# One-core vision-transformer block: hidden planes handled in pairs, a second result buffer, small products side by side, warm-up products, and a new static order and bank map

## The diff under test

1. `silu`, `ab`, `big`, `ys` and `yr` handle two of the eight planes in one instruction (128x1024), and `bf` joins the two running maxima. The centre tap and the convolution write into `y` in place; `cv` is gone.
2. `h1` has two buffers, one for odd and one for even chunks. `ef` writes its result into `h1` in place of `res`, and the output is stored from there; `ln` waits for the store of two chunks ago.
3. `xb` is eight products of 256 columns in four column groups of the array (was four of 512 in two). The mix of `g` runs with 64 rows at two row positions, half of them zero weights, 256 columns each. `w2` is two products of 64 rows at two row positions, into two banks, read by two ACT instructions. `fs` is one product of 512 columns for each bank, instead of two of 256.
4. Nine products of zeros run on PE before the first data arrive.
5. `ORDER` is new in all four chunks, and banks come from a written-out list of digits, so any job can take any of the eight banks.

The diff, cut to its core:

```diff
+NWARM = 9
 ORDER = """
-za1.0 za0.0 z1.0 z0.0 ez1.0 idb.0 ez0.0 h0.0 h1.0 eh0.0 d0.0 x0.0 za0.1 eh1.0 d1.0 x1.0 xa.0 xb.0 exa.0 mwk1.0 ...
+za0.0 za1.0 z1.0 z0.0 ez1.0 ez0.0 za0.1 h0.0 h1.0 eh0.0 d0.0 x0.0 za1.1 eh1.0 d1.0 x1.0 xa.0 cen.0 xb.0 exa.0 mwk0.0 ...
...
-l0.3 fin0.1 mx.2 lr0.3 fs.2 emx.2 sc2.2 l1.3 s2.2 es2.2 nb0.3 lr1.3 ys0.2 ys1.2 yr0.2 ys2.2 yr1.2 fa0.2 ...
-yr4.2 fa3.2 ys6.2 yr5.2 fa4.2 ys7.2 yr6.2 fa5.2 nb1.3 yr7.2 fa6.2 fa7.2 ef0.2 ef1.2 ln0.3 ln1.3 am0.3 am1.3 xq0.3 ...
+l1.3 nb0.3 emx.2 lr1.3 ln0.3 sc2.2 am0.3 s2.2 fs.2 es2.2 nb1.3 ln1.3 ys0.2 ys1.2 yr0.2 ys2.2 fa0.2 yr1.2 fa1.2 ys3.2 fa2.2 yr2.2 fa3.2 am1.3 fa4.2
+xq0.3 fa5.2 yr3.2 qt0.3 xq1.3 fa6.2 fa7.2 eqt0.3 qt1.3 ef0.2 u0.3 eqt1.3 ...
...
-            own = (5, 6, 7) if job[0] in "usfq" or job == "mx" or job[:2] == "tu" else (0, 1, 2, 3, 4)
-            b = min((b for b in own if free[b] < n), key=lambda b: free[b])
+            b = int(next(digits))
...
+            pe.wait_ge(zeroed, 1)
+            for _ in range(NWARM):
+                nc.tensor.matmul(ps("z0", 0)[:, :], zerob[:, :], zerob[:, :].unsqueeze(1).to_broadcast([P, NT, P]), start=True, stop=True)
...
             def xb(it):
+                c = TILES[it] * P // 2
...
-                    for rows in (slice(0, 32), slice(32, 64)):
-                        last = nc.tensor.matmul(ps("xb", it)[rows, 0:TILES[it] * P], w("wx1", j)[:, P:160], xmix[:, j, 0:TILES[it] * P], start=(j == 0), stop=(j == 1))
+                    for q in range(4):
+                        part = q % 2
+                        last = nc.tensor.matmul(ps("xb", it)[32 * q:32 * q + 32, 0:c], w("wx1", j)[:, P:160], xmix[:, j, part * c:(part + 1) * c],
+                                                start=(j == 0), stop=(j == 1))
...
+            def mug(j, it):
+                c, rows = TILES[it] * P // 2, slice(64 * j, 64 * j + 64)
+                pe.wait_ge(*made("exb", it))
+                begin(f"mg{j}", it)
+                for part in range(2):
+                    last = nc.tensor.matmul(ps(f"mg{j}", it)[:, part * c:(part + 1) * c], wx2b_sb[rows, part, j * P:(j + 1) * P], xpb[rows, 0:c], start=True, stop=True)
...
             def w2(it):
...
-                    last = nc.tensor.matmul(ps("w2", it)[:, part * c:(part + 1) * c], (w("ww2"), ww2b)[part][:, :], wh[:, 0:c], start=True, stop=True)
+                    rows = slice(64 * part, 64 * part + 64)
+                    last = nc.tensor.matmul(ps(f"wd{part}", it)[:, 0:c], (w("ww2"), ww2b)[part][rows, :], wh[rows, 0:c], start=True, stop=True)
...
             def down_first(it):
...
-                for n in range(TILES[it]):
-                    last = nc.tensor.matmul(ps(f"f{n // 2}", it)[:, (n % 2) * D:(n % 2 + 1) * D], lessw[:, :], colsum[:, :], start=(n % 2 == 0), stop=False)
+                for half in range(halves(it)):
+                    last = nc.tensor.matmul(ps(f"f{half}", it)[:, :], lessw[:, :], colsum[:, :].unsqueeze(1).to_broadcast([P, 2, D]), start=True, stop=False)
...
             def down(m, it):
-                pe.wait_ge(*made(f"yr{m}", it))
+                pe.wait_ge(*made(f"yr{m // 2}", it))
...
             def token_norm(half, it):
                 act.wait_ge(*made(f"nb{half}", it))
-                if it and half < halves(it - 1):
-                    act.wait_ge(*made(f"ef{half}", it - 1))
+                if it >= 2:
+                    act.wait_ge(out_done[it % 2], out_of(it - 2))
...
             def to_whole(half, it):
-                    act.wait_ge(*made("ys7", it - 1))
+                    act.wait_ge(*made("ys3", it - 1))
...
-            def silu(m, it):
-                c = TILES[it] * P
-                act.wait_ge(*made(f"conv{m}", it))
-                if it:
-                    act.wait_ge(*made(f"fa{m}", it - 1))
-                nc.scalar.activation(y[:, m, 0:c], cv[:, m % 2, 0:c], ACT.Silu).then_inc(made(f"silu{m}", it)[0], 1)
+            def silu(two, it):
+                planes = y[:, 2 * two:2 * two + 2, 0:TILES[it] * P]
+                for m in (2 * two, 2 * two + 1):
+                    act.wait_ge(*made(f"conv{m}", it))
+                nc.scalar.activation(planes, planes, ACT.Silu).then_inc(made(f"silu{two}", it)[0], 1)
...
-            def larger(m, it):
+            def larger(two, it):
...
-                nc.vector.tensor_tensor(ymax[:, 0:c], ymax[:, 0:c], sizes[:, m % 2, 0:c], ALU.max).then_inc(made(f"big{m}", it)[0], 1)
+                nc.vector.tensor_tensor(tops[:, :, 0:c], tops[:, :, 0:c], sizes[:, :, 0:c], ALU.max).then_inc(made(f"big{two}", it)[0], 1)
+
+            def largest_of_two(it):
+                nc.vector.tensor_tensor(tops[:, 0, 0:c], tops[:, 0, 0:c], tops[:, 1, 0:c], ALU.max).then_inc(made("bf", it)[0], 1)
...
-            def ys(m, it):
+            def ys(two, it):
+                planes = y[:, 2 * two:2 * two + 2, 0:c]
+                nc.vector.tensor_tensor(planes, planes, S2[:, 0:c].unsqueeze(1).to_broadcast([P, 2, c]), ALU.mult).then_inc(made(f"ys{two}", it)[0], 1)
```

More of the change, by code:

```diff
@@ L40 @@
 NDX = 4
+NWARM = 9
+ZEROED = 4
 MIX = [("w", 1), ("k", 2), ("r", 0), ("v", 3), ("g", 4)]
@@ L51 @@
[L51 to L54, removed]
@@ L131 @@
 EMPTIES |= {f"u{m}": f"eu{m}" for m in range(NM)} | {f"tu{m}": f"conv{m}" for m in range(NM)}
-BEGINS = {"a0": ["a"], "yh": ["y0", "y1"], "fs": ["f0", "f1"], "za0": ["z0"], "za1": ["z1"]}
+BEGINS = {"a0": ["a"], "w2": ["wd0", "wd1"], "yh": ["y0", "y1"], "fs": ["f0", "f1"], "za0": ["z0"], "za1": ["z1"]}
+BANKS = """
+01234510341031042531034520341205313523453425324531234531627513467462746576403615204730523041672367324251374521432514765437642170265314027315
+0432165047354015420653201547354673546736065104720132540567456376347635475673645736
+"""
 def banks():
-    place = {stage: n for n, stage in enumerate(LISTED)}
-    free = {b: -1 for b in range(8)}
+    digits = iter("".join(BANKS.split()))
     held, bank, before = {}, {}, {}
-    for n, (name, it) in enumerate(LISTED):
+    for name, it in LISTED:
         for job in BEGINS.get(name, [name] if name in EMPTIES and name not in ("y0", "y1", "z0", "z1") else []):
@@ L219, in vit_block @@
         nb1 = sb("nb1", [P, NT])
-        h1 = sb("h1", [P, NT, D])
+        h1s = [sb(f"h1_{n}", [P, NT, D]) for n in range(2)]
         am1 = sb("am1", [P, NT])
@@ L334, in _ @@
                 sp.dma_start(attw_sb[:, a:b], attw[:, a:b]).then_inc(w_att, 16)
-            for j in range(2):
-                sp.dma_start(wx2b_sb[32 * j:32 * j + 32, :], wx2b).then_inc(w_att, 16)
+            sp.wait_ge(zeroed, ZEROED)
+            for q in range(4):
+                sp.dma_start(wx2b_sb[32 * q:32 * q + 32, q % 2, :], wx2b).then_inc(w_att, 16)
             load(1, 1)
@@ L347, in _ @@
                     store(int(name[-1]), it)
-            sp.wait_ge(out_done, out_of(NPC - 1))
+            for it in (NPC - 2, NPC - 1):
+                sp.wait_ge(out_done[it % 2], out_of(it))
         @block.tensor
         def _(pe):
+            pe.wait_ge(zeroed, 1)
+            for _ in range(NWARM):
+                nc.tensor.matmul(ps("z0", 0)[:, :], zerob[:, :], zerob[:, :].unsqueeze(1).to_broadcast([P, NT, P]), start=True, stop=True)
             def begin(job, it):
@@ L397, in xb @@
                 for j in range(2):
-                    for rows in (slice(0, 32), slice(32, 64)):
-                        last = nc.tensor.matmul(ps("xb", it)[rows, 0:TILES[it] * P], w("wx1", j)[:, P:160], xmix[:, j, 0:TILES[it] * P], start=(j == 0), stop=(j == 1))
+                    for q in range(4):
+                        part = q % 2
+                        last = nc.tensor.matmul(ps("xb", it)[32 * q:32 * q + 32, 0:c], w("wx1", j)[:, P:160], xmix[:, j, part * c:(part + 1) * c],
+                                                start=(j == 0), stop=(j == 1))
                 over(last, "xb", it)
             def mu(name, j, it):
-                n = dict(MIX)[name]
-                lo, src, wt = (32 * j, xpb, wx2b_sb) if n == 4 else (32 * n, xpa, w("wx2"))
-                pe.wait_ge(*made("exb" if n == 4 else "exa", it))
+                lo = 32 * dict(MIX)[name]
+                pe.wait_ge(*made("exa", it))
                 begin(f"m{name}{j}", it)
-                product(f"m{name}{j}", it, [wt[lo:lo + 32, j * P:(j + 1) * P]], [src[lo:lo + 32, 0:TILES[it] * P]])
+                product(f"m{name}{j}", it, [w("wx2")[lo:lo + 32, j * P:(j + 1) * P]], [xpa[lo:lo + 32, 0:TILES[it] * P]])
+            def mug(j, it):
[4 more added lines that the diff above has]
+                    last = nc.tensor.matmul(ps(f"mg{j}", it)[:, part * c:(part + 1) * c], wx2b_sb[rows, part, j * P:(j + 1) * P], xpb[rows, 0:c], start=True, stop=True)
+                over(last, f"mg{j}", it)
             def mixed(name, it):
@@ L435, in w2 @@
                 pe.wait_ge(*made("ew1", it))
-                if it == 0:
-                    pe.wait_ge(zeroed, 4)
-                begin("w2", it)
                 for part in range(2):
```

(51 more changed lines are left out.)

126 lines of the change are left out of this document (61 added, 65 removed).

## The program it belongs to

```python
h = silu(patches @ W1 + b1) @ W2 + b2                  # 768 -> 256 -> 256
# attention, 4 heads, 16 steps per image
delta = shift(h) - h
xp  = tanh((h + delta * mu_x) @ Wx1.T)                 # five groups of 32
mus = einsum(xp, Wx2) + x_bias                         # one mix for each of r, w, k, v, g
r, k, v, g = ((h + delta * mu) @ W.T for each)
w = -exp(tanh((h + delta * mu_w) @ Ww1.T) @ Ww2.T + bw2)
o_t = r_t . (S + bonus k_t v_t);  S = exp(w_t) S + k_t v_t
h = layernorm(h + (groupnorm(o) * silu(g)) @ Wo.T)
# feed-forward, activations rounded to 8 bits by token, weights to -1, 0, 1
u = act_quant(h) @ weight_quant(w1).T                  # 256 -> 1024
u = silu(depthwise_conv3(u) + conv_b)
h = layernorm(h + act_quant(u) @ weight_quant(w2).T)   # 1024 -> 256
```

## The kernel as it stood

| | before |
|---|---|
| time, median of 3 | 312.19 us (311.67 to 312.2) |
| the profiled execution's own time | 310.0 us |
| span of its profile | 307.9 us |
| PE busy | 261.3 us (85%), 1262 instructions |
| DVE busy | 237.1 us (77%), 472 instructions |
| ACT busy | 194.6 us (63%), 331 instructions |
| POOL busy | 78.4 us (25%), 72 instructions |
| mean granted clock of PE | 0.939 |

### Its profile

The page is one execution under the profiler, slowest core; times in us unless marked ns, Lnnn a source line. Parts: engine busy times, 40 slices in busy tenths (PEclk is TensorE's granted clock), DMA queues, the critical chain, the costliest instruction groups (busy, mean ns, idle before and its releaser), DMA issues.

```text
span 307.9 us, 4123 instructions
## 1 busy us (share of the span) xinstructions
PE 261.3 (85%) x1262; PEld 149.2 (48%) x1262; DVE 237.1 (77%) x472; ACT 194.6 (63%) x331; POOL 78.4 (25%) x72
## 2 busy tenths in 40 slices
PE   3989999999999999998999999999999565744470
PEld 1433346475653754663455656644547444323250
DVE  0015799979697399899997898999989996479564
ACT  1022063532386998573988996548799866899562
POOL 1000870037713022008701320187007110100001
PEclk9999999999999999999999999999999998775565
DMA  7588003200000001500010000000000010000101
GB/s 216 176 297 365 0 2 102 89 16 0 1 2 0 2 0 14 192 2 0 1 68 2 0 3 0 2 0 2 0 2 1 0 71 0 0 0 0 69 2 68
DMA packets 5093, 13.61 MB, mean 44 GB/s; under 512 B 720, under 2 KB 2000, under 8 KB 4688
## 3 DMA queue, kind: packets, MB, share of 16 engines
q1 hardware_dynamic: 3776, 12.06, 11.2%
q10 hardware_dynamic: 1296, 1.29, 1.3%
HBM read 11.25 MB, written 2.10 MB: 43 GB/s over the span
## 4 chain that ended last, share of the span: by engine, by line
PE 48%; DVE 21%; issue 16%; ACT 7%; POOL 5%; DMA 1%; ACTq 0%; POOLq 0%; DVEq 0%
PE bank L363 14%; PE bank L376 10%; PE bank L523 4%; PE bank L552 4%; PE bank L583 3%; POOL mix L1099 3%; DVE mix L874 2%; PE bank L451 2%; PE bank L491 2%; DVE cv L1021 2%; POOL ostd L1109 2%; PE bank L399 2%; ACT cv L770 2%; PE bank L561 1%; DMA tokw_sb<-in_tokw 1%
## 5 line engine op out<-in xcount | busy, mean ns | idle before, releaser
L1099 POOL TENSOR_TENSOR mix<-mix,h 128x512 f32<-128x512 f32 x40 | 51.2, 1302 | 78.1 <-DVE mix L874 78.1
L376 PE MATMUL bank<-xT,tokw_sb 128*128 128x512 f32 x96 | 46.0, 628 | 5.1 <-DMA tokw_sb<-in_tokw 5.1
L1116 POOL TENSOR_TENSOR rs<-mv,cst 128x2 f32<-128x2 f32 x16 | 12.6, 787 | 103.6 <-DVE mv L975 103.1
L1021 DVE SCALAR_TENSOR_TENSOR cv<-bank,col,cv 128x480 f32<-128x480 f32 x32 | 22.8, 713 | 13.2 <-ACT cv L770 13.2
L874 DVE SCALAR_TENSOR_TENSOR mix<-bank,col,delta 128x512 f32<-128x512 f32 x40 | 28.2, 743 | 5.2 <-PE bank L363 5.2
L376 PEld LDWEIGHTS bank<-xT,tokw_sb 128*128 128x128 f32 x96 | 18.6, 201 | 27.5 <-issue 20.5
L363 PE MATMUL bank<-mix,attw_sb 128*128 128x512 f32 x64 | 30.1, 601 | 0.2 <-POOL mix L1099 0.2
L770 ACT ACTIVATE cv<-bank,col 128x512 f32<-128x512 f32 x32 | 24.5, 775 | 2.3 <-PE bank L561 1.2
L1109 POOL TENSOR_TENSOR ostd<-ovar,cst 128x8 f32<-128x8 f32 x8 | 13.9, 1736 | 43.5 <-DVE ovar L952 43.3
L561 PE MATMUL bank<-cst,ut 128*128 128x128 f32 x128 | 20.0, 296 | 4.6 <-ACT ut L625 2.5
L1024 DVE SCALAR_TENSOR_TENSOR cv<-bank,col,cv 128x480 f32<-128x480 f32 x32 | 23.0, 718 | 1.1
(11 more groups left out here) (123 smaller groups left out, 475.3 us busy)
## 6 DMA issues: line engine op xcount, KB each, us to landing
xT<-in_x SPq DMA_DIRECT2D x6, 768.0 KB, 4.3
y<-in_ffw SPq DMA_DIRECT2D x2, 1024.0 KB, 9.2
out_dram<-res SPq DMA_DIRECT2D x8, 256.0 KB, 2.1
xT<-in_x SPq DMA_DIRECT2D x6, 256.0 KB, 6.1
attw_sb<-in_attw SPq DMA_DIRECT2D x1, 1088.0 KB, 6.5
tokw_sb<-in_tokw ACTq DMA_DIRECT2D x6, 128.0 KB, 6.3
tokw_sb<-in_tokw ACTq DMA_DIRECT2D x1, 256.0 KB, 7.3
cst<-in_consts ACTq DMA_DIRECT2D x1, 210.0 KB, 7.0
```

The lines of the kernel that those rows point to most:

```text
L376: last = nc.tensor.matmul(ps(f"z{j}", it)[:, 0:c], tokw_sb[:, t, j * P:(j + 1) * P], xT[:, t, 0:c], start=(t == 0), stop=(t == KT - 1))
L1021: nc.vector.scalar_tensor_tensor(out=c3[:, :, 1:L], in0=u3[:, :, 0:L - 1], scalar=col[:, c:c + 1], in1=c3[:, :, 1:L], op0=ALU.mult, op1=AL ...
L1099: nc.gpsimd.tensor_tensor(mix[:, n, 0:c], mix[:, n, 0:c], h0s[it % 2][:, j, 0:c], ALU.add).then_inc(made(f"pm{name}{j}", it)[0], 1)
```

## Timing with the edit

The kernel now needs 3.9% less time.

| | before | after |
|---|---|---|
| time, median | 312.09 us (311.67 to 312.2) | 299.67 us (298.06 to 301.97) |
| ratio | | 0.961, 95% interval 0.9545 to 0.9675 |
| the profiled execution's own time | 310.0 us | 298.06 us |
| span of its profile | 307.9 us | 296.2 us |
| PE busy | 261.3 us | 255.5 us, 1311 instructions |

The kernel became 12.4 us faster. The medians and ratios in this document leave out slow executions, over 1.5% above the fastest of the same kernel in its session: one of four with the small products in their old shapes (919.03 us), two of seven with single planes (302.87 us, whose trace is the one that is read, and 302.83 us), and three of thirteen of the kernel before.

The account below looks back on a forecast made before the run. TensorE was taken to bound the kernel up to about 240 us, then a chain through VectorE and ScalarE. Gains of 7 + 4.5 - 1 = 10.5 us took 312.2 to 301.7, predicted as 302 us, range 295 to 308.

Parts of the forecast that it names:

- TensorE bounds the first 240 us, so its time pays nearly in full: Up to about 240 us: TensorE is busy 38.80 of 40 us from 200 to 240, so removed time pays; 7 us net.
- The g mix: In the part TensorE bounds: the new forms of the g mix and fs save 0.8 us together.
- The warm-up spares 1.2 us: At the kernel's start: products of zeros spare the slow first products, estimated at 1.2 us.
- The last norm no longer waits: 4.5 us: Chain after 240 us: with two buffers the last chunk's norm starts without waiting; up to 5.2 us earlier, taken as 4.5.
- Pairs cost 1 us net: Last chunk's convolution stretch: pairs spare about 1.5 us, but longer hand-overs at row ends cost about 2.5; net loss 1.
- fitting losses: In the part TensorE bounds: 1 us taken off the 8.2 us sum of savings, leaving 7.
- The strongest way to be slower: New order and bank map make TensorE wait for ScalarE or VectorE where it bounds: 3.5 us a chunk, 315 us.

## Looking back

### Why the prediction was right

The prediction said 302 us within 295 to 308, from 312.2; measured were 299.67 us. It was right in its two main mechanisms: TensorE's time pays in the part that TensorE bounds, and the last chunk's norm no longer waits. The start of the last output product (`y` of the last chunk) ends the first part. Up to it the traces give 8.25 us (244.85 to 236.60), where 7 were forecast, and behind it 3.45 us (63.05 to 59.60), where 3.5 were (4.5 for the norm, less 1 for the pairs). The second match is luck in part: the 3.45 us are 5.73 gained between the down product and the first u product and 1.17 at the end, less 3.47 lost ahead of the down product, most of which the sum had no term for. (The down product is that of the chunk before the last; its end is followed by the last chunk's u product.)

**What the 12.4 us are.** Three parts of the change make the gain, shown by taking all three away together: the kernel then took 311.59 us, 0.9971 of the kernel before (0.9922 to 1.002). Singly, the kernel took 307.22 us with the last chunk's first norm put back behind the residual stage of the chunk before (7.5 us more than 299.67), 303.87 us with the small products in their old shapes (4.2 more), and 300.64 us without the warm-up (1.0 more). By the ratios it is 6.9, 3.7 and 1.0 us, and only the first of the three stands clear of the changed kernel (0.9832, 0.9703 to 0.9961, against 0.961, 0.9545 to 0.9675); the other two are shown by the start of the last output product, one trace each, at a mean granted clock of 1.00 up to there. The 8.25 us of the first part are the small products' 3.64, the warm-up's 0.7 to 1.8, and 2.95 that order, banks and the rest bring (below). The main cause is the early norm of the last chunk, which the second result buffer and the new order allow together; second are the small products side by side.

**"TensorE bounds the first 240 us, so its time pays nearly in full": right, too large in size.** The old shapes of xb and w2 put 4.7 us of TensorE time back, and the last output product then started 3.64 us later. The prediction halved 4.9 us for w2, the sum of two listed groups, but those overlap, and their time together was 4.21, of which 1.4 went. xb gave 3.3 of the 3.8 forecast. The g mix gave nothing (4.5 us in the old shape, 4.6 in the new one, in the same order). The Trainium skill, "TensorE: Matmul & The Clock Gate", Part 3 (Packing small matmuls), says that small products at different tile positions run concurrently in the same array; the traces agree, as xb with four column groups took 4.3 us instead of 7.6, and w2's two halves at two row positions 2.81 us instead of 4.21.

**"The warm-up spares 1.2 us": right within what varies.** The warm-up is nine products of zeros ahead of the first data. Without it the last output product started 0.73 us later in one execution. The slow phase of the first products lasted to about 9 us in that one and to about 11 us in two others without warm-up, so the worth is 0.7 to 1.8 us.

**"The last norm no longer waits: 4.5 us": right mechanism, a little too small.** The forecast took the time from the end of the scaling (256.59) to the rounding (261.81), 5.2 us, less a bit, and said that the rounding would then wait for the scaling. It does: in the changed kernel it starts at 250.66, 0.09 us behind the end of the scaling (245.94 + 4.63 = 250.57), so 5.1 of the 5.2 us went. On TensorE, the time from the end of the down product to the first u product fell from 5.96 us to 0.23, by 5.7. With the norm put back behind the residual stage it was 6.26 us. That wait of 6.0 us also slowed the work behind it: the next nine u products took 3.77 us at a granted clock of 0.56, where nine took 2.10 to 2.24 us at 1.00 in three kernels with the early norm. The two together, 7.5 to 7.7 us, come near to what the median rose by (7.5 us, 6.9 by the ratios). In the profiled executions the stretch behind the last output product grew by more, 10.6 us; 2.6 us of this lie ahead of the wait, in output and down products at a lower granted clock, and are not shown to come from the norm.

**"Pairs cost 1 us net": neither shown nor ruled out.** With single planes and hand-overs by plane the kernel took 298.32 us; the difference, 1.4 us by the ratios, is within the intervals. The price of a hand-over is real: with single planes the down product of the chunk before started 10.79 us behind the last output product and not 11.71, with output products of 5.41 us in both. The saving is smaller than the lengths of the instructions suggest. One plane of 512 columns takes ScalarE 0.624 us and two in one instruction 1.061, which is 0.19 us less a pair; but instructions in a row overlap, and ScalarE's busy time is 183.1 us with the 48 pairs and 187.0 with single planes, so 0.08 us a pair. The Trainium skill, "VectorE: DVE Perf Modes", in the section on the TRN2 errata, gives 224 cycles at 1.2 GHz as the fixed term of a ScalarE instruction from SBUF to SBUF, an estimate of 0.187 us; the trace agrees with 0.19 for the lengths of single instructions.

**What the prediction did not have.** It took 1 us off for fitting losses. In fact order, banks and the rest brought the last output product 2.95 us forward (241.90 against 244.85 with the three parts taken away), of which 1.65 us is less busy time of TensorE (229.53 to 227.88) and the remaining 1.3 less idle time; which of these parts does it was not taken apart. And, but for the pairs, it had no term for what lies between the last output product and the down product. With the three parts taken away the stretch behind the last output product was 5.65 us longer than before. 1.72 us are the output products (3.69 to 5.41 us, at a granted clock of 0.68 and not 1.00) and 1.24 us the down product (5.33 to 6.57, at 0.54 and not 0.68). 0.80 us is the new order, in which VectorE takes the norm's statistics ahead of the maxima for the tokens' scale, and 0.96 us the first pair, scaled and rounded before the down product can start; this last is one of the hand-overs in the prediction's term for pairs. The remaining 0.9 us lie behind the down product. These two parts, 2.95 us gained and 5.65 lost, leave 2.7 us in the two traces and 0.9 by the ratio of 0.9971; that they nearly cancel is luck, and is why the sum came out near.

**The strongest way to be slower**, that the new order would make TensorE wait in the stretch that it bounds, did not happen on any scale that matters. It was priced at 3.5 us a chunk, which from 301.7 us makes 315.7 and not the 315 that it says. The one wait that grew is the last, that of the last output product for VectorE's product of attention and gate (`og`): 3.68 us instead of 2.95. The other waits of TensorE between 22 us and there:

```profile
PE bank L575 <- ACT xqT L648: 1.0, 1, 1.0
PE bank L584 <- ACT ut L648: 0.9, 1, 0.9
PE bank L546 <- DVE og L993: 0.8, 1, 0.8
PE bank L591 <- DVE tops L1066: 0.5, 1, 0.5
PE bank L606 <- ACT y L824: 0.4, 1, 0.4
PE bank L524 <- DVE og L985: 0.4, 1, 0.4
```

The columns are the total, the number of waits and the longest, in us. These six are 4.0 us in 214, and the largest is 1.0.

### What to carry to other kernels

Find the stretch that one engine bounds and the stretch that a chain bounds, and price a change in each by its own rule: TensorE time in the first pays for the most part (3.64 of 4.7 us here), and in the second only what moves the last wait counts. At the end of a pipelined kernel, where no other work fills a wait, a buffer that lets the last piece start ahead of the rest of the piece before is worth its wait (6.0 us here) and what the wait costs the products behind it (about 1.5 us here). Handling two planes in one instruction makes the first hand-over of a row later (0.96 us here), which counts where a chain bounds. Compare landmarks in the traces (the start of the same product) and not only the ends: here two unforeseen parts of 3 and 6 us would have stayed hidden in a sum near zero. And compare a stretch only with its spread: the end of the kernel, with the same code, took 59.60 us in one execution and 61.27 in another.

### What the runs showed of the hardware that was not expected

A wait of TensorE can cost more than itself. After 3.68 us of waiting the output products took 5.41 us at a mean granted clock of 0.69 (the stretch from 236.6 to 242.1 us), a part of it at 1.2 and a part at 2.4 GHz; after 2.95 us, in the kernel before, they took 3.69 us at 1.00. In the six traces of the changed kernel and its variants with a wait of 3.67 to 3.70 us at this place they took 5.15 to 6.36 us. With the same wait filled by 14 products of zeros they took 3.72 us at 1.00. The Trainium skill, "TensorE: Matmul & The Clock Gate", in the section on HAM oscillation, says that gaps in TensorE's work bring the lower clock back; these rows agree.

At the start the products of the kernel before ran at half pace (the longest record took 1190 ns, the median record 592) while the granted-clock column read 1.00; the pace of the records was the only sign of it, and its end differed by about 2 us between executions without the warm-up. And once, between 200 and 210 us of the profiled execution with single planes, the granted clock was 0.57 with TensorE busy all the time:

```profile
200.00:210.00 10.00, 10.00 (x37) 4.86 (x36) 7.98 (x21) 2.98 (x6) 8.10 (x7) 0.57 0.00 1
```

Its cause was not looked for.
